# Edge attention of a graph network: from the norm of the gathered rows to the scatter-adds in one stage

## The edit

L2 is arranged anew. `qkv_edges`, `patch_last_rows` and the separate `accumulate` are gone. The last graph attention layer adds `x1` itself and stores `x2` in edge order; `plain_y`, in chunks of 14 tiles beside the three graph attention layers, stores `x2` and `yn` (its sum with the norm) of all nodes, and no q is projected there. One stage `attention` gathers the source's `x2` row per edge, normalises it and the edge-order row, spreads the tail's norm over its run by a scan, transposes and projects both, forms the messages, merges equal sources in groups of four and three tiles, and scatter-adds into `res`, which is now indexed by the row where the source is found. Its GpSimd program has in each turn seven gathers, then four scatter-adds (after the three of the turn before have landed), then three (after the four have landed). `out_edges` divides and normalises the edge-order rows. `first_of_source` works on groups of four and three tiles and moves beside the first graph convolution; the zeros of `res` (85 stores in place of 57) move from the first stage beside graph attention layer 1. `gates` gathers by row in place of by node.

```diff
-        run(g, aggregate(g, "gcn1"), rows(g, "h2"))
+        run(g, aggregate(g, "gcn1"), rows(g, "h2"), first_of_source(g))
...
-        run(g, gat(g, 0), rows(g, "qy", 0, NCH // 2))
-        run(g, gat(g, 1), first_of_source(g))
-        run(g, gat(g, 2), rows(g, "qy", NCH // 2, NCH))
-        run(g, rows(g, "qkv_edges"))
-        patch_last_rows(nc, t, d, g)
+        run(g, gat(g, 0), plain_y(g, 0, 9))
+        run(g, gat(g, 1), plain_y(g, 9, 18), zero_sums(g))
+        run(g, gat(g, 2), plain_y(g, 18, NCH // 2))
         run(g, attention(g))
-        run(g, accumulate(g))
+        run(g, rows(g, "out_edges"))
         run(g, rows(g, "out"))
...
 def prepare(nc, t, d, g):
...
-            sp.wait_ge(st["k"], 3)
-
-            with sp.Fori(0, NCH + 1) as i:
-                sp.dma_start(d["res"][bass.ds(i * CR, CR), :].rearrange("(p c) d -> p (c d)", c=C),
-                             zero[:]).then_inc(st["out"], 16)
-            sp.wait_ge(st["out"], 16 * (NCH + 1))
             sp.wait_ge(st["sq"], 3)
...
+def zero_sums(g):
...
+    def store(sp, n):
+        sp.wait_ge(st["k"], 1)
+        sp.dma_start(d["res"][n * CR:(n + 1) * CR, :].rearrange("(p c) d -> p (c d)", c=C), zero[:]).then_inc(st["out"], 16)
...
+def plain_y(g, start, stop):
...
+    def stats(v, n):
...
+        v.tensor_tensor(X[:, k], A[:, n % 3], over(brow[:].unsqueeze(1), [P, C2, D]), ALU.add)
+        v.drain()
+        norm_stats(v, st, X[:, k], small[:, k], S6)
...
+    def sum_y(v, n):
...
+        v.tensor_tensor(Y[:, k], X[:, k], H[:, k], ALU.add).then_inc(st["y"], 1)
...
 def first_of_source(g):
...
+        for tiles in groups:
+            for c in tiles:
+                a, cols = c - tiles[0], (c - tiles[0] + 1) * P
+                v.scalar_tensor_tensor(out=junk[:, c, 0:cols], in0=SR[:, n % 2, tiles[0] * P:tiles[0] * P + cols],
...
 def attention(g):
...
+    groups = ((0, 1, 2, 3), (4, 5, 6))
+    pairs = ((0, 1), (2, 3), (4, 5), (6,))
...
+    def gather(po, m, tiles):
+        n, b = chunk_of(m), m % 3
+        po.wait_ge(st["y"], max(m - 2, 0))
+        for c in tiles:
+            po.indirect_dma_start(out=XX[:, b, c, :], out_offset=None, in_=d["x2"],
+                                  in_offset=bass.IndirectOffsetOnAxis(ap=IDR[:, R_SRCROW, n * C + c:n * C + c + 1], axis=0),
...
+    def accumulate(po, m, h):
+        n, k = chunk_of(m), m % 2
+        po.wait_ge(st["de"], 2 * m + h + 1)
+
+        po.wait_ge(add[1 - h], base[f"add{1 - h}"] + (64 * (m + 1) if h else 48 * m))
+        for c in groups[h]:
+            po.indirect_dma_start(out=d["res"], in_=O[:, k, c, :], in_offset=None,
+                                  out_offset=bass.IndirectOffsetOnAxis(ap=IDR[:, R_ADD, n * C + c:n * C + c + 1], axis=0),
+                                  bounds_check=g["last_of"][RES], oob_is_err=True,
+                                  compute_op=ALU.add).then_inc(add[h], 16)
...
+    def spread(v, m):
...
+        v.tensor_tensor(YS[:, k], XX[:, b, 0:C], HS[:, k], ALU.add)
+        v.wait_ge(st["h"], m + 1)
+        v.tensor_tensor(YT[:, k], XX[:, b, C:C2], HD[:, k].rearrange("p e c -> p c e"), ALU.add).then_inc(st["y"], 1)
...
+        v.tensor_tensor_scan(SPR[:, k].rearrange("p e c -> p (e c)")[:, ::-1], FN[:, k].rearrange("p e c -> p (e c)")[:, ::-1],
+                             HD[:, k].rearrange("p e c -> p (e c)")[:, ::-1], 0.0, ALU.mult, ALU.add).then_inc(st["sp"], 1)
...
+    def turn(pe, m):
+        k = m % 2
+        for i in range(4):
+            side, tiles = i // 2, groups[i % 2]
+            if i == 0:
+                pe.wait_ge(st["hs"], m + 1)
+            if i == 2:
+                pe.wait_ge(st["sp"], m + 1)
+            pe.wait_ge(st["ht"], max(4 * m + i - 1, 0))
+            for c in tiles:
+                last = nc.tensor.transpose(...)
...
+    def merge(pe, m):
...
+            for i, c in enumerate(tiles):
+                for a in tiles:
+                    last = nc.tensor.matmul(ps[:, 3072 + 512 * h + i * P:3072 + 512 * h + i * P + WM],
+                                            S[:, k, a, i * P:(i + 1) * P], MS[:, k, a, :],
+                                            start=(a == tiles[0]), stop=(a == tiles[-1]))
...
+    w.on("sync", (load, 0), (store, 3), before=begin_sp, after=end_sp)
+    w.on("gpsimd", (gather_a, 0), (gather_b, 0), (add_a, 4), (add_b, 4), before=begin_po, after=end_po)
+    w.on("vector", (stats, 1), (build_s, 3), (shift, 1), (scores, 2), (spread, 1), (messages, 2), before=begin_v)
+    w.on("scalar", (merged, 4), (turned, 2), (keep_kv, 2), (root, 1), (apply, 1), (exps, 2), before=begin_act)
+    w.on("tensor", (turn, 2), (multiply, 2), (merge, 3), before=lambda pe: pe.wait_ge(st["w"], 48))
```

More of the change, by code:

```diff
@@ L639, in rows @@
     norm = kind not in ("h2", "x1")
-    product = kind != "out"
-    width = {"gt": GW, "gt_edges": GW, "qkv_edges": 3 * D}.get(kind, D)
+    sums = kind.startswith("out")
+    product = not sums
+    width = {"gt": GW, "gt_edges": GW}.get(kind, D)
     bias = kind in ("h1", "h2", "x1")
     G = len(groups_of(width))
-    has_y = kind in ("qy", "qkv_edges", "out")
+    has_y = sums
     NB = 4
@@ L730, in stats @@
             v.wait_ge(st["y"], at("y", n, NB))
[L731 to L737, removed]
+        if sums:
             v.tensor_scalar(rb[:], R2[:, b, :, D:D + HEADS], 1.0e-8, None, ALU.add)
@@ L798, in apply @@
             act.wait_ge(st["y"], at("y", n, HB))
-        if kind == "out":
+        if sums:
             act.wait_ge(sh[b], 16 * j)
@@ L936, in sync @@
                     .then_inc(st["w"], 16)
[L937 to L944, removed]
+    n = 32 if layer else 48 if gat is not None else 0
     def vector(v):
@@ L1334, in gat @@
     table = d[("gt", "gt2", "gt3")[layer]]
-    to = d[("gt2", "gt3", "zr")[layer]]
+    to = d[("gt2", "gt3", "x2")[layer]]
     column = R_SRCROW2 if layer else R_SRCROW
@@ new lines, in zero_sums, with clear, end @@
+def zero_sums(g):
+    nc, d = g["nc"], g["d"]
+    st = Stage(nc, "zero", ["k", "out"], [])
+    w = Work(st, RES // CR)
+    zero = st.sb("zero", [P, C * (D + HEADS)])
+    def clear(po):
+        po.memset(zero[:], 0.0).then_inc(st["k"], 1)
+    def store(sp, n):
+        sp.wait_ge(st["k"], 1)
+        sp.dma_start(d["res"][n * CR:(n + 1) * CR, :].rearrange("(p c) d -> p (c d)", c=C), zero[:]).then_inc(st["out"], 16)
+    def end(sp):
+        sp.wait_ge(st["out"], 16 * (RES // CR))
+    w.on("gpsimd", before=clear)
+    w.on("sync", (store, 0), after=end)
+    return w
@@ new lines, in plain_y, with rows_of, begin_sp, load @@
+def plain_y(g, start, stop):
+    nc, t, d = g["nc"], g["t"], g["d"]
+    st = Stage(nc, f"py{start}", ["w", "ld0", "ld1", "ld2", "st0", "st1", "var", "root", "nb", "h", "y"], [])
+    w = Work(st, stop - start)
+    C2 = 2 * C
+    A = st.sb("A", [P, 3, C2, D])
+    X = st.sb("X", [P, 2, C2, D])
+    H = st.sb("H", [P, 2, C2, D])
+    Y = st.sb("Y", [P, 2, C2, D])
+    S6 = st.sb("S6", [P, C2, 6])
+    small = st.sb("small", [P, 2, 5, C2])
+    brow = st.sb("brow", [P, D])
+    ld, sto = [st["ld0"], st["ld1"], st["ld2"]], [st["st0"], st["st1"]]
+    def rows_of(table, n, base):
+        return table[base + (start + n) * C2 * P:base + (start + n + 1) * C2 * P, :].rearrange("(p c) d -> p c d", c=C2)
+    def begin_sp(sp):
+        sp.dma_start(brow[:], over(t["gat_b"][2:3, :], [P, D])).then_inc(st["w"], 16)
+    def load(sp, n):
+        sp.wait_ge(st["var"], max(n - 2, 0))
+        sp.dma_start(A[:, n % 3], rows_of(d["x1"], n, EP)).then_inc(ld[n % 3], 16)
+    def begin_v(v):
+        v.wait_ge(st["w"], 16)
+        v.tensor_scalar(brow[:], brow[:], 0.0, None, ALU.max)
+        v.drain()
+    def stats(v, n):
+        k = n % 2
+        v.wait_ge(ld[n % 3], 16 * (n // 3 + 1))
+        v.wait_ge(sto[k], 32 * (n // 2))
+        v.wait_ge(st["h"], max(n - 1, 0))
+        v.tensor_tensor(X[:, k], A[:, n % 3], over(brow[:].unsqueeze(1), [P, C2, D]), ALU.add)
+        v.drain()
+        norm_stats(v, st, X[:, k], small[:, k], S6)
+    def root(act, n):
+        act.wait_ge(st["var"], n + 1)
+        act.activation(small[:, n % 2, 3, :], small[:, n % 2, 1, :], ACT.Sqrt, bias=g["eps_col"][:], scale=1.0 / D)\
+            .then_inc(st["root"], 1)
+    def shift(v, n):
+        v.wait_ge(st["root"], n + 1)
+        norm_shift(v, st, small[:, n % 2])
+    def apply(act, n):
+        k = n % 2
+        act.wait_ge(st["nb"], n + 1)
+        act.wait_ge(st["y"], max(n - 1, 0))
+        for c in range(C2):
+            last = act.activation(H[:, k, c, :], X[:, k, c, :], ACT.Relu, bias=small[:, k, 4, c:c + 1],
+                                  scale=small[:, k, 2, c:c + 1])
+        last.then_inc(st["h"], 1)
+    def sum_y(v, n):
+        k = n % 2
+        v.wait_ge(st["h"], n + 1)
+        v.wait_ge(sto[k], 32 * (n // 2))
+        v.tensor_tensor(Y[:, k], X[:, k], H[:, k], ALU.add).then_inc(st["y"], 1)
+    def store(sp, n):
+        k = n % 2
+        sp.wait_ge(st["y"], n + 1)
```

(179 more changed lines are left out.)

445 lines of the change are left out of this document (149 added, 296 removed).

## The program it belongs to

```python
h = jnp.maximum(_layernorm(x, axis=-1), 0.0)
x = x + _L2_gnn_ref(h, L2_gnn_qW, L2_gnn_kW, L2_gnn_vW, src, dst)
...
def _L2_gnn_ref(embeds, qW, kW, vW, rows, cols):      # rows = src, cols = dst
    q = (embeds[rows] @ qW).reshape(e, HEADS, dh)
    k = (embeds[cols] @ kW).reshape(e, HEADS, dh)
    v = (embeds[cols] @ vW).reshape(e, HEADS, dh)
    scores = jnp.clip(jnp.einsum('ehd,ehd->eh', q, k), -10.0, 10.0)
    exp_s = jnp.exp(scores)
    norms = jax.ops.segment_sum(exp_s, rows, num_segments=nvar)[rows]
    w = exp_s / (norms + 1e-08)
    res = jax.ops.segment_sum(w[:, :, None] * v, rows, num_segments=nvar).reshape(nvar, d)
    return embeds + res
```

## Baseline

| | us |
|---|---|
| median of 3 executions | 5512.89 (5512.59 to 5515.33) |
| the profiled execution | 5505.56 |
| its span | 5503.8 |

### Its profile

The page is one execution under the profiler, slowest core; times in us unless marked ns, Lnnn a source line. Parts: engine busy times, 40 slices in busy tenths (PEclk is TensorE's granted clock), DMA queues, the critical chain, the costliest instruction groups (busy, mean ns, idle before and its releaser), DMA issues. The chain is left out here.

```text
span 5503.8 us, 65192 instructions
## 1 busy us (share of the span) xinstructions
PE 2971.4 (54%) x16909; PEld 2704.1 (49%) x16909; DVE 3437.4 (62%) x11320; ACT 2180.7 (40%) x5397; POOL 3237.1 (59%) x2821
## 2 busy tenths in 40 slices
PE   2775665688688756723323347645777000444364
PEld 1665665688678656623313334444777000444364
DVE  4885343477787678869978855344322684555686
ACT  2663222122588657722236645311000464444300
POOL 2555777556454067468847627675676324777377
PEclk9985777799789656555555556666988555666665
DMA  7996666688688445434437557575544686455453
GB/s 270 306 306 219 210 207 207 204 288 295 197 247 235 144 121 169 154 83 116 117 88 164 158 152 204 159 202 144 82 71 61 222 313 213 118 121 126 102 155 105
DMA packets 860588, 970.98 MB, mean 176 GB/s; under 512 B 557946, under 2 KB 638674, under 8 KB 860222
## 3 DMA queue, kind: packets, MB, share of 16 engines
q1 hardware_dynamic: 475710, 463.71, 27.3%
q0 software_dynamic: 128864, 201.42, 17.7%
q10 hardware_dynamic: 255648, 301.71, 15.9%
HBM read 537.28 MB, written 433.89 MB: 176 GB/s over the span
## 5 line engine op out<-in xcount | busy, mean ns | idle before, releaser
L1413 POOL DMA_INDIRECT gat_G<-gt,IDR x588 | 804.6, 1368 | 432.0 <-POOLq L74 205.8
L1048 POOL DMA_INDIRECT a_gcn_G<-h,IDX x392 | 405.0, 1033 | 350.2 <-PE ps L1118 191.8
L1926 POOL DMA_INDIRECT gate_R<-hy,IDX x392 | 404.4, 1032 | 132.7 <-issue 121.4
L1944 PE MATMUL ps<-ident,gate_R 128*96 128x128 f32 x392 | 90.0, 422 | 678.6 <-DMA gate_R<-hy,IDX 678.6
L1944 PEld LDWEIGHTS ps<-ident,gate_R 128*96 128x96 f32 x392 | 74.9, 199 | 690.2 <-issue 389.8
L1854 POOL DMA_INDIRECT res<-acc_O,IDX x196 | 311.6, 1590 | 170.2 <-ACT acc_O L1847 116.5
L1837 PE MATMUL ps<-acc_MS,acc_S 128*128 128x100 f32 x2744 | 348.9, 295 | 108.8 <-ACT acc_O L1847 84.8
L1837 PEld LDWEIGHTS ps<-acc_MS,acc_S 128*128 128x128 f32 x2744 | 345.4, 211 | 112.4 <-issue 88.1
L1116 PE MATMUL ps<-a_gcn_S,a_gcn_G 128*96 128x128 f32 x1176 | 277.8, 325 | 212.3 <-issue 188.5
L1101 ACT ACTIVATE a_gcn_DG<-ident,META 128x128 f32<-128x128 f32 x588 | 180.9, 388 | 529.2 <-DVE a_gcn_S L1079 529.2
L516 POOL DMA_INDIRECT find_S<-search,find_kc x196 | 199.5, 1018 | 255.6 <-DVE find_kc L510 203.9
(11 more groups left out here) (399 smaller groups left out, 9757.3 us busy)
## 6 DMA issues: line engine op xcount, KB each, us to landing
hx<-r_h_XH ACTq DMA_DIRECT2D x56, 672.0 KB, 4.4
h<-r_h_O ACTq DMA_DIRECT2D x112, 336.0 KB, 4.2
a_gcn_DR<-in_dst_lin SPq DMA_DIRECT2D x84, 448.0 KB, 7.0
hy<-r_out_HY ACTq DMA_DIRECT2D x56, 672.0 KB, 3.0
nr<-gat_N SPq DMA_DIRECT2D x84, 364.0 KB, 2.3
gt<-r_gt_O ACTq DMA_DIRECT2D x56, 364.0 KB
gt<-gat_O SPq DMA_DIRECT2D x56, 364.0 KB, 2.8
res<-prep_zero SPq DMA_DIRECT2D x57, 350.0 KB, 4.3
```

What stands on the lines that cost most here:

```text
L1048: po.indirect_dma_start(out=G[:, k, c, :], out_offset=None, in_=table, in_offset=bass.IndirectOffsetOnAxis(ap=rows_of[:, n * C + c:n * C + ...
L1413: po.indirect_dma_start(out=G[:, b, c, :], out_offset=None, in_=table, in_offset=bass.IndirectOffsetOnAxis(ap=index[:, n * C + c:n * C + c ...
L1926: po.indirect_dma_start(out=R[:, k, s * C + c, :], out_offset=None, in_=d["hy"], in_offset=bass.IndirectOffsetOnAxis(ap=g["IDX"][:, column ...
```

## A guess before measuring

The prediction summed stage by stage, with VectorE bounding attention layer 1 and GpSimd pacing the new L2 stage: 5513 - 38 (zeros) - 100 (attention layers) - 20 (L2) + 5 (first convolution) = 5360 us, 5240 to 5510 eight times in ten.

## On the chip

The kernel now needs 2.8% less time.

| | before | after |
|---|---|---|
| median (us) | 5514.11 (4 executions, 5512.59 to 5524.9) | 5363.53 (4 executions, 5358.5 to 5371.61) |
| ratio | | 0.9724, 95% interval 0.9706 to 0.9743 |
| profiled execution (us) | 5505.56, span 5503.8 | 5367.3, span 5365.6 |

What follows compares the result with a forecast made beforehand.

Steps and rivals of the forecast that it cites:

- GpSimd's pace in the fused stage: New L2 stage: GpSimd sets the pace, seven gathers, seven scatter-adds, some 3 us waiting and descriptor work, 28 us per chunk.
- The L2 term: Edge-attention layer, q, k, v to accumulation: 1045 us before, 1025 us after (850 plus about 175), a gain of 20 us.
- 2 to 3 us for descriptor work that VectorE's two-operand passes lengthen: New L2 stage: surcharge per chunk on GpSimd's gathers and scatter-adds, counted within the 28 us.
- the 1045 us: Kernel before: length of the L2 stages from q, k, v to the accumulation, about 3240 to 4285 us.
- The output stage for edges: L2's out_edges: adds about 175 us, half of out's 310 us and a start.
- The 850 us: New L2 stage: its whole length, from 28 chunks and five turns of filling and emptying, at 28 us per chunk.
- The prediction's strongest way to the other side: New L2 stage: chain doesn't overlap across turns, chunk 36 us, stage 1100 us, kernel about 5600 us; slower overall given 0.19.
- TensorE's loop: New L2 stage: 53 small products and their evictions, in series with norm and scan, about 25 us, close to GpSimd's 28.
- The term of the three attention layers: Graph attention layers 0 to 2 of L1: 100 us gained in all, most of it in layer 1.
- VectorE's smaller load: Graph attention layer 1, bound by VectorE (54.6 of 60 us busy): 134 us of search leaves, plain_y returns about 75 us.
- the floor: Graph attention layers: gathers of 1.32 us in all keep a layer from falling below 260 us plus its start and end.
- The zeros and the first convolution: Zeros' stores leaving the first stage take about 38 us with them; first-source search adds 5 us to the first convolution.

## Looking back

### Why the prediction was right, and where its terms were wrong

The forecast was 5360 us and the kernel took 5363.53 us (0.9724 of before). The sign was right, and GpSimd's pace in the fused stage was rightly read. That the size came out so close was luck: the part of the gain in the edge-attention layer (L2) was 111 us larger than forecast, and the part in the three graph attention layers 92 us smaller.

**Main cause.** The kernel is faster because a stage of 307 us, in which TensorE and ScalarE projected q, k and v in edge order and GpSimd patched rows, no longer exists by itself. The projections now run inside the stage in which GpSimd gathers and scatter-adds, and there they cost next to nothing: with 8 of 14 products left out, 91 us of TensorE's work, that stage went from 758.8 to 755.2 us, hardly more than it varies by without any edit (756.4 to 760.5). The stage itself is as long as the two that it replaced (275.3 us of gathers and messages, 480.7 us of accumulation). GpSimd's gathers and scatter-adds, one after the other with their issue, made 627 us of those two and make 640 us of the new one; the rest is waiting, filling and emptying. With the order of GpSimd's program alone changed so that gathers cover the landing of scatter-adds, the stage fell to 707.4 us and the kernel to 5313.75 us, with all projections still in it. What the gain costs is a new output stage for edge-order rows, 173.4 us. The balance, 307.1 + 756.0 - 758.8 - 173.4, is 130.9 us of the 138.2 us between the two profiled spans. The removed row scatters of the old projection stage were not what made it long: the kernel before without them took 5519.17 us (one execution) beside 5519.34 us with them, and the stage 297 us in place of 299.

**The L2 term: right in what sets the pace, too small by 111 us.** The prediction let GpSimd set the pace of the new stage, with seven gathers, seven scatter-adds and about 3 us of waiting for the first four to land. That held: gathers took 1.08 us and scatter-adds 1.66 us, with 0.3 us of issue each, and the wait was 2.8 us on average. What failed was a surcharge of "2 to 3 us for descriptor work that VectorE's two-operand passes lengthen": against 1.02 and 1.59 us in the stages before, that is 0.06 and 0.07 us for each, about 0.9 us in a chunk. A turn (one chunk) was 25.2 us and not 28, and the stage 759 us and not 850. The old stages were also 18 us longer together than the 1045 us read off by slices of 60 us. The output stage for edges was forecast at 175 us and took 173.4.

The 850 us themselves don't come out of the prediction's own terms: 28 chunks and five turns of filling and emptying are 33 turns, and at 28 us each they make 924 us. With 924 us, L2 would have been forecast to lose 54 us in place of gaining 20, and the kernel to take 5434 us; that slip too helped the number. Filling and emptying took 53 us, about two turns. The prediction's strongest way to the other side, a chain of transposes, norm, scan and scores that doesn't overlap and takes 36 us a chunk, didn't occur. Its estimate that TensorE's loop comes close to the turn, about 25 us, was too high: with GpSimd's order changed a turn took 23 us with the whole loop in it.

**The term of the three attention layers: wrong, 100 us expected, 8 measured.** The step that failed is that VectorE's smaller load would shorten the layers. VectorE fell from 340 us busy in 380 us of layer 1 to 241, and the layer stayed at 438 us. Three things took the gain: two costs at which the prediction put nothing, and a floor that it set too low. First, the new work on plain rows made VectorE stand still, for some 11 us before each of 13 of its 28 chunks and for 3 us before 9 others, because it waited to reuse a buffer whose stores were issued late; with these stores one step earlier and nothing else changed, the three layers lost 66 us and the kernel took 5299.07 us. In layer 1 the gathers did end 21 us sooner after the layer's start than before the change, but the time from the last gather to the layer's end grew from 66 to 88 us. Second, the zeros' stores cost layer 1 about 11 us, seen when they were put back in the first stage (layer 1 427.1 us in place of 438.5, the kernel 5406.99 us). Third, GpSimd's own gathers are the floor: even without the stalls layer 0 had 196 gathers of 1.36 us and 0.30 us of issue, 325 of its 383 us, without waiting for any engine. The prediction had set the floor at 260 us plus the layer's start and end, from gathers of 1.02 + 0.30 us, though the layers' own gathers took 1.37 us on average in the kernel before. Before the change, too, the gathers of layer 1 ran without waiting for any engine, 361 of its 438 us, so VectorE's load was not its only limit. The change shortened them from 1.54 to 1.30 us, but in layers 0 and 2 they became longer, 1.31 and 1.43 us in place of 1.27 and 1.30. The stalls and the zeros, each measured by itself, make 77 of the 92 us that the term missed.

**The zeros and the first convolution: right in sign, 6 and 8 us off.** The first stage lost 31.5 us (38 forecast). The search for first sources beside the first convolution cost 13.2 us (5 forecast); that stage was 559 to 564 us in four other runs with the search there, and 551 in both profiles without it. Another 12.5 us in the rest of the convolutions and the tables are not explained: that stretch took 931 to 940 us in the five profiles of changed kernels, and 920 and 929 us in two profiles of the kernel before in which it was the same program.

### What to carry to other kernels

When stages are folded into one, add up the work of the engine that paces them, one instruction after the other, and its waits: here the fused stage was no shorter than the two whose work that engine took over, and the gain was the work of other engines that disappeared beneath it. Give the sum a second reading, term by term; here one term was counted otherwise than it was written, and it changed the forecast by 74 us. Work moved into another stage's slack has to be followed to the reuse of its buffers: a store issued one step late can hold an engine in the middle of its program and eat what its smaller load saves. When an engine runs ahead of another, a stall of the slower one shows at the stage's end and not where it happens: 55 of the 66 us came off there. Waits for a landing can be covered by putting independent descriptor work of the same engine between, here 51 us for exchanging two words.

### What the runs showed of the hardware

A gather by GpSimd is recorded with 1.00 us on a quiet VectorE and with up to 2.2 us when it begins while VectorE runs a pass over two tensors in SBUF. In layer 0 of the changed kernel (timeline of both engines):

```profile
2129.96 1.00 POOL L1308 DMA_INDIRECT gat_G<-gt,IDR  x1 [0.30 <-issue]
...
2133.67 1.37 DVE L1342 TENSOR_TENSOR gat_MSG<-gat_G,gat_EXD 128x672 f32<-128x672 f32 x1
2134.48 1.31 POOL L1308 DMA_INDIRECT gat_G<-gt,IDR  x1 [0.30 <-issue]
...
2135.67 1.62 DVE L1350 TENSOR_TENSOR_SCAN gat_ACC<-gat_DEC,gat_MSG 128x700 f32<-128x700 f32 x1
2136.09 2.01 POOL L1308 DMA_INDIRECT gat_G<-gt,IDR  x1 [0.30 <-issue]
...
2138.27 1.35 DVE L1361 TENSOR_TENSOR gat_N<-gat_ACC,gat_RD 128x672 f32<-128x672 f32 x1
2138.41 2.05 POOL L1308 DMA_INDIRECT gat_G<-gt,IDR  x1 [0.30 <-issue]
```

In the last three pairs the gather begins within the pass and ends about 0.8 us after it (2135.79 after 2135.04, 2138.10 after 2137.29, 2140.46 after 2139.62). The whole of layer 0 is like this: 78 gathers begin within a two-tensor pass of 0.8 us or more, at least 0.25 us before its end, and each ends 0.74 to 0.88 us after that pass; the 33 that begin shortly before such a pass, or with it, take 1.00 to 1.12 us.

The Trainium skill, page "GPSIMD Engine Reference", section "1. Specifications", says that GpSimd shares its SBUF interfaces with VectorE and contends with VectorE instructions that have two SBUF inputs. The trace agrees, and gives the size for gathers: up to 1.0 us more in the lines shown, by how much of the pass is left when the gather begins. Over layer 0 that is 1.31 us on average in place of 1.00, and 1.36 us with the plain rows' stores moved; in the fused stage it is 1.08.

A scatter-add is recorded with 1.55 us, where a plain gather or scatter takes 1.00, and its data has landed only some time after the record ends: in the 27 turns that wait, 2.4 to 4.0 us pass until GpSimd is released, 2.8 us on average. The Trainium skill, page "Perfetto Trace Analysis", section "DMA Instruction — SWDGE (GPSIMD)", says that such a record ends when the descriptors are written and not when the data has moved. The trace agrees, with 2.75 us between the record's end and the release in the turn shown.
